# Branch layout of the edge bodies, loops from the first body, and a last step of two tiles

### Which function is being tuned?

```python
h = silu(edge_scalars @ (Wfc1 / 4));  w = h @ (Wfc2 / 8)          # 192 weights an edge
w0, w1, w2, w3 = w[:, :64], w[:, 64:128], w[:, 128:160], w[:, 160:192]
e0, e1 = f0[edge_src], f1[edge_src]                               # gather of projected rows
mid0 = w0 * e0 * sh0
mid1 = w3 * einsum('eum,em->eu', e1, sh1) / sqrt(3)
mid2 = w1[:, :, None] * e0[:, :, None] * sh1[:, None, :]
mid3 = w2[:, :, None] * e1 * sh0[:, :, None]
n0, n1, n2, n3 = segment sums (layer 0: means) of mid0..mid3 by edge_dst
conv = linear(n0, n1, n2, n3)
x = layernorm(x + self_term + factor * conv)
```

### What does the change do?

On TensorE and VectorE the branch of a body now stands ahead of the usual steps, and the steps with further sums come behind them; the usual steps end with a jump over those, and a branch hint for that jump is marked at their start. The loops of ScalarE, VectorE and TensorE start at body 0; semaphores get a head start so that the waits hold for the first steps too, and VectorE clears one PSUM tile at the start of a layer and makes one more window sum there. The last step of a layer has two tiles instead of four (782 tiles hold the 100,000 edges). GpSimd's last body stands outside its loop.

```diff
+U_LAST = -(-E // P) - U * (NS - 1)
+AHEAD = 2
+def tiles_in(last, q):
+    return U_LAST if last and q == 3 else U
...
             for l in range(2):
-                gather_body(l, 0, l == 0)
-                with pool.Fori(1, NB) as b:
-                    gather_body(l, b, False)
+                gather_body(l, 0, l == 0, False)
+                with pool.Fori(1, NB - 1) as b:
+                    gather_body(l, b, False, False)
+                gather_body(l, NB - 1, False, True)
...
+            vec.sem_inc(s_hT, AHEAD)
+            vec.sem_inc(s_wfree, AHEAD)
+            vec.sem_inc(s_acc, AHEAD - 1)
...
-            def edge_body(l, b, first, last):
+            def edge_body(l, b, last):
                 *base, before, after = row_of(b)
-                with vec.If(after > before):
-                    edge_steps(l, b, first, last, base, True)
-                with vec.Else():
-                    edge_steps(l, b, first, last, base, False)
+                name = f"vector_{l}_{int(last)}"
+                vec.br_cond(after > before, name + "_further", name + "_plain")
+                with nc.body(name + "_plain", valid_engines=[vec.engine]):
+                    told = vec.mark_branch_hint_location()
+                    edge_steps(l, b, last, base, False)
+                    vec.br(name + "_end").branch_hint(told)
+                with nc.body(name + "_further", valid_engines=[vec.engine]):
+                    edge_steps(l, b, last, base, True)
+                    vec.br(name + "_end")
+                nc.switch_bb(name + "_end")
...
-                    if not (first and q == 0):
-                        add_up(l, s - 1, 1 - k, base[q])
+                    add_up(l, s - 1, 1 - k, base[q])
...
+                vec.memset(s_ps(1), 0.0).then_inc(s_acc, 1)
...
-                edge_body(l, 0, True, False)
-                with vec.Fori(1, NB - 1) as b:
-                    edge_body(l, b, False, False)
-                edge_body(l, NB - 1, False, True)
+                with vec.Fori(0, NB - 1) as b:
+                    edge_body(l, b, False)
+                edge_body(l, NB - 1, True)
...
-            def sums(k, onehot, width):
+            def sums(k, onehot, width, n):
                 for c in range(4):
-                    for u in range(U):
+                    for u in range(n):
                         ins = pe.matmul(s_ps(k)[:, c, 0:width], msg[:, k, u, c, :], onehot[:, u, :],
-                                        start=(u == 0), stop=(u == U - 1))
+                                        start=(u == 0), stop=(u == n - 1))
...
-                with pe.If(after > before):
-                    edge_steps(l, b, last, True)
-                with pe.Else():
-                    edge_steps(l, b, last, False)
+                name = f"tensor_{l}_{int(last)}"
+                pe.br_cond(after > before, name + "_further", name + "_plain")
+                with nc.body(name + "_plain", valid_engines=[pe.engine]):
+                    told = pe.mark_branch_hint_location()
+                    edge_steps(l, b, last, False)
+                    pe.br(name + "_end").branch_hint(told)
+                with nc.body(name + "_further", valid_engines=[pe.engine]):
+                    edge_steps(l, b, last, True)
+                    pe.br(name + "_end")
+                nc.switch_bb(name + "_end")
...
-                edge_body(l, 0, False)
-                with pe.Fori(1, NB - 1) as b:
+                with pe.Fori(0, NB - 1) as b:
                     edge_body(l, b, False)
                 edge_body(l, NB - 1, True)
```

More of the change, by code:

```diff
@@ L101, in gnn @@
         dst_i = sb("dst_i", [P, NS * U], i32)
-        rel = sb("rel", [P, 2, NS * U])
+        rel = sb("rel", [P, 2, (NS + 1) * U])
         rows_i = sb("rows_i", [NS // 2, 2, SE], i32)
@@ L110, in gnn @@
         zero_f = sb("zero_f", [1, NS])
-        extra_at = sb("extra_at", [1, NS + 4], i32)
+        extra_at = sb("extra_at", [1, NS + 5], i32)
         body_row = sb("body_row", [1, 8 * (NB + 1)], i32)
@@ L197, in gnn @@
         s_go = sem("s_go")
+        s_free = sem("s_free")
         s_h = sem("s_h")
@@ L240, in gnn, with gathered @@
         s_out = sem("s_out")
+        def gathered(l, b, q, last=False):
+            short = 16 * (U - U_LAST) if q == 3 else 0
+            return 64 * (NB * l + b + 1) - short * (l + last)
         block = ctx.enter_context(nc.Block())
@@ L265, in load_half @@
                 if not first:
-                    sp.wait_ge(s_gath[2 * half], 64 * B)
-                    sp.wait_ge(s_gath[2 * half + 1], 64 * B)
+                    for q in (2 * half, 2 * half + 1):
+                        sp.wait_ge(s_gath[q], gathered(l, b - 1, q))
+                        sp.sem_inc(s_free, 1)
                 sp.dma_start(idx[:, half, :], src_t[:, ds((b * 2 + half) * 2 * U, 2 * U)]).then_inc(s_idx[half], 16)
@@ L345, in _, with gather_body @@
             pool.memset(acc[:, 0:2, :], 0.0).then_inc(s_acc0, 1)
-            def gather_body(l, b, first):
+            def gather_body(l, b, first, last):
                 B = NB * l + b
@@ L361, in gather_body @@
                     pool.sem_inc(s_go, 1)
-                    for u in range(U):
+                    for u in range(tiles_in(last, q)):
                         k = (q % 2) * U + u
@@ L389, in gate @@
                 act.wait_ge(s_h, T + 1)
-                if not (isinstance(T, int) and T < 2):
-                    act.wait_ge(s_hT, T - 1)
+                act.wait_ge(s_hT, T - 1 + AHEAD)
                 act.activation(sig[:, k, :], h_ps, ACT.Sigmoid, scale=FC_SCALE[l]).then_inc(s_sig, 1)
@@ L401, in edge_body @@
                         gate(l, T + 1, 1 - k)
-                    act.wait_ge(s_gath[q], 64 * (B + 1))
+                    act.wait_ge(s_gath[q], gathered(l, b, q, last))
                     if k == 0:
                         act.wait_ge(s_sh[half], 16 * (B + 1))
-                    if not (isinstance(T, int) and T < 2):
-                        act.wait_ge(s_wfree, T - 1)
-                    for u in range(U):
+                    act.wait_ge(s_wfree, T - 1 + AHEAD)
+                    for u in range(tiles_in(last, q)):
                         ins = act.activation(e_sh0[:, k, u, :], e_src[:, q, u, :], ACT.Copy,
@@ L503, in _ @@
                 gate(l, NS * l, 0)
-                edge_body(l, 0, False)
-                with act.Fori(1, NB - 1) as b:
+                with act.Fori(0, NB - 1) as b:
                     edge_body(l, b, False)
@@ L574, in _ @@
                     then(vec.tensor_copy(more_f[:, :], more_i[:, :]))
-                    vec.tensor_tensor_scan(extra_at[0:1, 1:NS + 1], more_f[:, :], zero_f[:, :], 0.0, ALU.add,
+                    vec.tensor_tensor_scan(extra_at[0:1, 2:NS + 2], more_f[:, :], zero_f[:, :], 0.0, ALU.add,
                                            ALU.add).then_inc(s_xtab, 1)
@@ L578, in _ @@
                     by_body = base_i[0:1, :].rearrange("p (b q) -> p b q", q=4)
-                    extra_by_body = extra_at[0:1, 0:NS].rearrange("p (b q) -> p b q", q=4)
+                    extra_by_body = extra_at[0:1, 1:NS + 1].rearrange("p (b q) -> p b q", q=4)
                     vec.tensor_copy(rows[:, 0:NB, 1:4], by_body[:, :, 0:3])
@@ L585, in _ @@
                     vec.tensor_copy(rows[:, 1:NB + 1, 4:5], extra_by_body[:, :, 3:4])
-                    vec.tensor_copy(rows[:, 0:NB, 7:8], extra_at[0:1, 4:NS + 4].rearrange("p (b q) -> p b q", q=4)[:, :, 0:1])\
+                    vec.tensor_copy(rows[:, 0:NB, 7:8], extra_at[0:1, 5:NS + 5].rearrange("p (b q) -> p b q", q=4)[:, :, 0:1])\
                         .then_inc(s_xtab, 1)
@@ L592, in _ @@
                     for l in range(2):
-                        ins = vec.tensor_tensor(rel[:, l, :].rearrange("p (s u) -> p s u", u=U),
+                        ins = vec.tensor_tensor(rel[:, l, U:].rearrange("p (s u) -> p s u", u=U),
                                                 dst_i[:, :].rearrange("p (s u) -> p s u", u=U),
@@ L601, in add_window, with is_hot @@
                 return vec.tensor_tensor(part, part, s_ps(k)[:, :, 0:width], ALU.add)
-            def is_hot(out_hot, l, s, first, width):
-                return vec.tensor_tensor(out_hot, rel[:, l, ds(U * s, U)].unsqueeze(2).broadcast_to([P, U, width]),
-                                         iota[:, first:first + width].unsqueeze(1).broadcast_to([P, U, width]),
+            def is_hot(out_hot, l, s, first, width, n=U):
+                return vec.tensor_tensor(out_hot, rel[:, l, ds(U * s + U, n)].unsqueeze(2).broadcast_to([P, n, width]),
+                                         iota[:, first:first + width].unsqueeze(1).broadcast_to([P, n, width]),
                                          ALU.is_equal)
@@ L617, in extra_before, with adds, add_further, further_of @@
             def extra_before(s):
-                return vec.value_load(extra_at[0:1, ds(s, 1)], min_val=0, max_val=NS * 49)
```

(105 more changed lines are left out.)

### Where does the old version spend its time?

One profiled execution on the slowest core, in us unless ns is written; L12 is line 12 of the kernel. 1 busy time (PEld: TensorE's weight loads), 2 busy tenths in 40 slices (PEclk: granted clock), 3 DMA queues, 4 the chain that ended last, 5 costly groups with the idle time before them and its releaser, 6 DMA issues.

```text
span 2125.7 us, 57020 instructions
## 1 busy us (share of the span) xinstructions
PE 1905.8 (90%) x17407; PEld 1612.4 (76%) x17408; DVE 1677.3 (79%) x4502; ACT 1487.0 (70%) x5259; POOL 1510.9 (71%) x1593
## 2 busy tenths in 40 slices
PE   9999899899898898988889989889899899898896
PEld 7787777777787777777777777777777777777776
DVE  5788888888888888887658888888888888888875
ACT  3687777777777777776457777777777777777764
POOL 4677777777777777777247777777777777777761
PEclk6999999999999999999999999999999999999998
DMA  6233333333333333333123333333333333333321
GB/s 185 70 76 75 74 73 76 73 74 75 74 73 74 75 74 73 75 73 74 26 63 77 73 76 73 74 74 75 73 75 74 74 73 76 73 74 74 74 65 39
DMA packets 162759, 158.02 MB, mean 74 GB/s; under 512 B 85699, under 2 KB 136312, under 8 KB 162714
## 3 DMA queue, kind: packets, MB, share of 16 engines
q0 software_dynamic: 75264, 128.55, 25.2%
q1 hardware_dynamic: 83914, 26.36, 5.2%
q10 hardware_dynamic: 3536, 2.52, 0.4%
HBM read 151.19 MB, written 6.10 MB: 74 GB/s over the span
## 4 chain that ended last, share of the span: by engine, by line
DVE 22%; issue 21%; POOL 18%; PE 17%; DMA 16%; ACT 3%; DVEq 2%; POOLq 1%; ACTq 0%; SPq 0%
POOL e_src L364 18%; DMA e_src<-ftab,idx 16%; PE PS L883 9%; DVE msg L702 3%; DVE hot L604 3%; DVE t L675 3%; PE PS L875 3%; DVE p L699 2%; DVE msg L709 2%; DVE hT L659 2%; PE PS L866 2%; DVE msg L701 1%; DVE msg L706 1%; PE PS L933 1%; ACT e_sh L409 1%
## 5 line engine op out<-in xcount | busy, mean ns | idle before, releaser
L364 POOL DMA_INDIRECT e_src<-ftab,idx x1568 | 1483.1, 946 | 515.7 <-issue 471.9
L883 PEld LDWEIGHTS PS<-hot,msg 128*97 128x97 f32 x12544 | 1136.8, 169 | 300.4 <-issue 174.1
L883 PE MATMUL PS<-hot,msg 128*97 128x97 f32 x12544 | 1196.7, 254 | 157.2 <-ACT msg L416 82.1
L416 ACT ACTIVATE msg<-p,sh 128x64 f32<-128x64 f32 x3136 | 790.7, 335 | 407.2 <-DVE p L699 406.9
L409 ACT ACTIVATE e_sh<-e_src,sh 128x160 f32<-128x160 f32 x1568 | 539.7, 416 | 6.5 <-DMA e_src<-ftab,idx 1.0
L667 DVE TENSOR_TENSOR em<-e_src,PS 128x384 f32<-128x384 f32 x392 | 217.0, 554 | 280.3 <-DMA e_src<-ftab,idx 279.2
L875 PE MATMUL PS<-w_sb,hT 64*128 64x192 f32 x3136 | 368.2, 352 | 33.5 <-DVE hT L659 17.1
L875 PEld LDWEIGHTS PS<-w_sb,hT 64*128 64x128 f32 x3136 | 251.9, 188 | 78.6 <-DVE hT L659 32.5
L866 PE MATMUL PS<-es,w_sb 32*128 32x256 f32 x784 | 276.8, 433 | 1.2 <-DVE XY L566 0.7
L393 ACT ACTIVATE sig<-PS 128x256 f32<-128x256 f32 x392 | 144.8, 369 | 145.5 <-PE PS L866 145.4
L675 DVE TENSOR_REDUCE t<-em 128x128 f32<-128x384 f32 x392 | 229.7, 586 | 0.0
(11 more groups left out here) (108 smaller groups left out, 429.7 us busy)
## 6 DMA issues: line engine op xcount, KB each, us to landing
e_src<-ftab,idx POOLq DMA_INDIRECT x1568
es<-es_t SPq DMA_DIRECT2D x196, 64.0 KB
idx<-src_t SPq DMA_DIRECT2D x196, 4.0 KB
sh<-sh_t SPq DMA_DIRECT2D x196, 16.0 KB
ftab<-FT ACTq DMA_DIRECT2D x6, 320.0 KB, 5.0
XY<-x_nodes SPq DMA_DIRECT2D x6, 320.0 KB, 7.6
ftab<-FT SPq DMA_DIRECT2D x6, 320.0 KB, 2.5
nodes_out<-XY SPq DMA_DIRECT2D x6, 320.0 KB
```

The costliest lines, as they stand in the source:

```text
L364: pool.indirect_dma_start(out=e_src[:, q, u, :], out_offset=None, in_=ftab, in_offset=bass.IndirectOffsetOnAxis(ap=idx[:, half, k:k + 1], ...
L416: ins = act.activation(msg[:, k, u, 1 + m, 0:S0], p1[:, k, u, :], ACT.Copy, scale=sh[:, half, k * U + u, 1 + m:2 + m])
L883: ins = pe.matmul(s_ps(k)[:, c, 0:width], msg[:, k, u, c, :], onehot[:, u, :], start=(u == 0), stop=(u == U - 1))
```

### How long did it take before?

| | before |
|---|---|
| median of 3 runs | 2123.62 us (2123.5 to 2124.89) |
| profiled execution, its time | 2127.61 us |
| profiled execution, its span | 2125.7 us |
| granted TensorE clock, mean | 0.971 |
| TensorE matmul (PE) busy | 1905.8 us, 90% |
| VectorE (DVE) busy | 1677.3 us, 79% |
| ScalarE (ACT) busy | 1487.0 us, 70% |
| GpSimd (POOL) busy | 1510.9 us, 71% |
| chain that ended last | DVE 22%, issue 21%, POOL 18%, PE 17%, DMA 16% |

### Faster or slower?

Change in run time: -0.39%.

The changed kernel takes 2115.56 us (median of 6 runs, 2114.6 to 2117.14) against 2123.57 us before (6 runs beside them, 2122.7 to 2127.3): ratio 0.9961, 95% interval 0.995 to 0.9972, so 8.0 us faster. Its profiled execution took 2115.73 us with a span of 2113.9 us. The execution profiled before was one of the longer ones (2127.61 us), so a difference of the two traces, 11.8 us, holds about 4 us more than a difference of the medians.

A forecast was written before the change was run, and what follows sets the result against it. The prediction took GpSimd's indirect gathers to set the pace in both layers. It summed 3.5 us (start of layer 0), 5 us (layout) and 5 us (two-tile step) to 13.5 us, giving 2110 us, range 2102 to 2117 us.

The forecast's parts named there:

- Inside the loops the gathers set the pace, a cheaper branch gains nothing there: Both layers' loops: one gather starts every 1.25 us while VectorE and TensorE wait for data, so a cheaper branch gains nothing.
- Starting the loops at the first body gives back 3.5 us in layer 0: Layer 0's second body: already-run loop code gives 4.1 us back, against about 1 us of added VectorE work; 3.5 counted.
- The layout gives 5 us and the short step another 5 us: Both layer ends: no jump at the last body's cold entry, 2.5 us a layer; shorter last sums, about 2.5 us a layer.
- the earlier end of the gathers is not on the chain: Last step of each layer: ending gathers earlier saves nothing; only shorter last sums (2.97 to 1.5 us) and halved operations do.
- The way to slower: New jump over further sums stalls TensorE in every body, near 3 us each, about 2400 us; chance of slower 0.04.

### Why was the prediction right in direction and range, and which steps failed?

**Outcome.** Forecast 2110 us within 2102 to 2117, measured 2115.56: inside, but 8.0 us gained where 13.5 were forecast.

**The main cause.** The gain was made at the ends of the layers, and most of it needs both edits. Two chains run side by side there and are nearly equally long: one starts with TensorE's pause at its first entry to the last body's code (3.0 us idle, then sums of 5.6 instead of 3.0 us at a granted clock of 0.51); the other starts with the landing of the last gather and goes through the messages of the last step. The new layout removes the pause, so it shortens only the first chain. The two-tile step takes work off the end of both. The traces show it in the time from the first gather of a layer to TensorE's first product behind the layer, in us:

| kernel | layer 0 | layer 1 |
|---|---|---|
| before | 998.1 (993.7 without waits) | 994.2 |
| before, with the new layout added | 994.1 | 994.0 |
| changed, with the layout undone | 991.9 | 990.2 |
| changed, with the last step back at four tiles | 997.7 (994.1 without waits) | 992.6 |
| changed | 988.5 | 988.0 |

"Without waits" leaves out what gathers near the start of layer 0 waited over the usual 0.3 us, 4.4 and 3.6 us in these two traces. Over both layers the new layout by itself gave nothing (0.2 us longer), with the loops from the first body 1.2 us, the two-tile step with these loops 5.8 us, and all of it 11.4 us. So the two parts together are worth 4.4 us more than the sum of the two apart.

In time: with only the layout undone the kernel took 0.999 of the one before (0.998 to 1.0), with only the short step undone 0.9993 (0.9983 to 1.0002), with the layout alone added to the kernel before 1.0013 (0.9995 to 1.003), and with all of the change 0.9961 (0.995 to 0.9972). Only with both is the gain clear of the noise. Where the 5.8 us of the short step went when the layout was undone, the trace shows: between the layers and behind layer 1 it lost 6.1 us against the kernel before, with the clock lowered for part of both stretches.

**"Inside the loops the gathers set the pace, a cheaper branch gains nothing there": held.** A gather starts every 1.25 us before and after, and each layer needs two gathers fewer, 2.5 us.

**"Starting the loops at the first body gives back 3.5 us in layer 0": this step failed.** The prediction took the gathers' waits of 3.30 and 1.43 us for the price of a first body outside the loop. With the first body outside again, and the rest of the change kept, no gather waited and the kernel took 2116.55 us against 2115.56. With the loops from the first body but four tiles in the last step, the traced execution had waits of 2.10 and 1.49 us again. Nor does a pause make the gathers wait by itself: in layer 1 of the kernel before, TensorE pauses 3.06 us at the same place and no gather waits. What sets the two traces with such waits apart is the clock early on: from 20 to 30 us it was 0.50 in both, and 0.79 to 1.00 in those of the other six kernels. The runs agree with this: with four tiles in the last step, the three executions of 2124.6 to 2125.4 us had mean clocks of 0.971 to 0.972, and the seven of 2119.8 to 2121.2 us 0.973 to 0.978. So the waits come with an early fall of the clock, and that the edit prevents this fall is not shown. The pause did not go either: in the changed kernel VectorE paused 3.94 us at the second body.

**"The layout gives 5 us and the short step another 5 us": the sum was about right, the separate terms were not.** Together they gave 11.4 us in the traces: 6.2 us behind the last gathers, 5.0 us for four gathers fewer and 0.2 us in the pace of the others. But the prediction priced them as two separate terms, and said that the earlier end of the gathers is not on the chain. That is true only while the pause is there. With the layout alone the chain ran through the last gather; TensorE waited 2.91 us for the last messages and then needed 4.48 us for sums that take 2.97 us at full clock. So the layout's term is nothing by itself. With the layout and the loops in place the short step is worth 10.2 us, since the chain that is left also gains from the earlier end of the gathers.

**What the prediction left out: 4.4 us given back between the layers.** It had no term for TensorE's clock there. Behind layer 0 the granted clock fell twice within some 30 us, down to 0.50, where it had been 1.00, and the stretch took 64.10 instead of 59.71 us. Two more products that keep TensorE busy there, work that nobody needs, made that stretch 58.72 us and the kernel 2111.91 us (4 runs). The Trainium skill, "TensorE: Matmul & The Clock Gate", section "Part 1: The HAM clock gate", says that the throttled state is the default and that activity releases it; the trace agrees, since added activity kept most of that stretch at full clock. What lets the clock fall in one kernel and not in another stays open. TensorE idled 2.44 us behind the last sums of layer 0 in the changed kernel, and 1.78 us before; but with the layout alone added to the kernel before, it idled the same 1.78 us and the stretch took 64.85 us at a clock down to 0.50 (ahead of its last sums TensorE had waited 3.27 us there, but it waited 3.32 us with four tiles in the last step of the changed kernel, and the stretch kept 1.00), while the changed kernel without its branch hints idled 2.40 us and kept 1.00. So the short step is not shown to be what costs these 4.4 us.

**How the 8.0 us come together.** 11.4 us at the ends less 4.4 us between the layers are 7.0 us, and the first gather starts 0.4 us earlier. The 0.6 us left lie within what the medians and the single traces can differ by. Of the 13.5 us forecast, the 3.5 us at the start of layer 0 are not in the gain of the medians, the ends gave 1.4 us more than the 10 us expected, and the 4.4 us between the layers had no term. That the time fell inside the range is in part luck, as the loss there was not foreseen. The two traces differ by 11.8 us, since the traced execution of the kernel before holds 4.4 us of waits besides; how much of them a usual execution has stays open.

**The way to slower** (a pause at the new jump in every body, 2400 us) did not come. Without the hint the kernel took 2115.1 us, so no benefit of the hint could be measured.

### What carries over to other kernels?

Before pricing two edits at the same point, follow both chains that end there: an edit that shortens only one of them may be worth nothing until another edit shortens the second, as the layout was here. Try such edits together before dropping one that showed no gain by itself. Before comparing the times of two kernels, compare the granted clock stretch by stretch, since what an edit gives in one place a lower clock can take back in another, and take the waits at the start of a trace for a property of that execution until a second trace shows them.

### What was not expected of the hardware?

- A pause of 3 to 4 us comes where a body's code or the jump back of a loop is first reached, on either engine, and it moves with the layout: TensorE 3.47 us (before, second body of layer 0), VectorE 3.94 us (changed), TensorE 4.14 us (changed, no hints). That it is the loading of code is argued from where it falls; the traces do not show it directly.
- The last gather of a layer took longer from its start to its first user than others: 4.27 us (layout alone) and 4.04 us (four tiles in the last step) where the usual ones take 2.6 us. It lengthens the chain that is left when the pause is gone. No run isolates why.
- Behind the same idle time of TensorE the clock fell in one kernel and not in another: at 2.4 us in the changed kernel and not in its twin without hints, at 1.8 us with the layout alone and not in the kernel before. In these traces 4 to 6 us hang on that between the layers, as much as on one of the edits.
